# Two graph layers on one core: the order of loads, of one low part and of the chunk sums in stage 6

**Profile.** How to read it: one execution, slowest core, us unless ns; L and a number is a source line. 1 busy time by engine, 2 the same in 40 slices (tenths; PEclk the granted TensorE clock), 3 DMA queues, 4 the chain that set the end, 5 groups by cost and what they waited for, 6 DMA issues and landing times.

```text
span 473.0 us, 4941 instructions
## 1 busy us (share of the span) xinstructions
PE 439.5 (93%) x1724; PEld 285.4 (60%) x1724; DVE 357.9 (76%) x546; ACT 239.1 (51%) x314; POOL 39.2 (8%) x46
## 2 busy tenths in 40 slices
PE   4688999999999968999999999899999999999994
PEld 0022434443465544657786677678788888888873
DVE  0020437979699595979667879899999998999793
ACT  1000000003427026735457678868979788888871
POOL 1010101010200200011001110100011010101011
PEclk9559599999999989999999999999999999999999
DMA  8999999899994999999877877899999999997001
GB/s 338 418 417 418 421 420 419 325 427 391 423 411 155 386 422 381 398 422 422 362 256 290 323 283 292 339 335 353 364 379 374 398 362 406 359 412 279 22 1 45
DMA packets 24648, 161.43 MB, mean 341 GB/s; under 512 B 2864, under 2 KB 3376, under 8 KB 5552
## 3 DMA queue, kind: packets, MB, share of 16 engines
q1 hardware_dynamic: 23472, 159.15, 84.5%
q10 hardware_dynamic: 1152, 1.97, 1.1%
HBM read 159.01 MB, written 2.10 MB: 341 GB/s over the span
## 4 chain that ended last, share of the span: by engine, by line
PE 65%; DMA 13%; DVE 11%; SPq 5%; issue 3%; ACT 2%; POOL 0%; DVEq 0%; ACTq 0%; POOLq 0%
PE bank L859 21%; PE bank L875 13%; PE bank L877 13%; PE bank L876 13%; DMA blocks<-adj_in 7%; DVE low_blocks L591 5%; DMA blocks<-rows_in 5%; SPq L360 3%; DVE work L584 3%; PE bank L929 2%; PE bank L892 1%; PE bank L917 1%; ACT hi_a L431 1%; DVE low_early L591 1%; SPq L375 0%
## 5 line engine op out<-in xcount | busy, mean ns | idle before, releaser
L591 DVE TENSOR_TENSOR low_blocks<-blocks,hi_a 128x1024 fp32r<-128x1024 f32 x164 | 194.9, 1216 | 21.3 <-ACT hi_a L431 21.0
L431 ACT ACTIVATE hi_a<-blocks 128x1024 fp32r<-128x1024 f32 x164 | 164.5, 1051 | 37.9 <-PE bank L877 32.3
L875 PE MATMUL bank<-hi_a,hi_x 128*128 128x512 f32 x256 | 103.1, 403 | 2.3 <-DVE low_blocks L591 2.3
L876 PE MATMUL bank<-low_blocks,hi_x 128*128 128x512 f32 x256 | 99.7, 390 | 0.0
L877 PE MATMUL bank<-hi_a,lo_x 128*128 128x512 f32 x256 | 99.7, 390 | 0.0
L859 PE MATMUL bank<-blocks,scaled 128*128 128x512 f32 x200 | 91.1, 610 | 0.0
L859 PEld LDWEIGHTS bank<-blocks,scaled 128*128 128x128 f32 x200 | 38.8, 196 | 45.9 <-issue 45.2
L584 DVE TENSOR_TENSOR work<-work,blocks 128x2048 f32<-128x2048 f32 x23 | 52.6, 2288 | 7.2 <-DMA blocks<-adj_in 6.5
L875 PEld LDWEIGHTS bank<-hi_a,hi_x 128*128 128x128 f32 x256 | 48.1, 188 | 16.4 <-DVE low_blocks L591 5.9
L876 PEld LDWEIGHTS bank<-low_blocks,hi_x 128*128 128x128 f32 x256 | 48.1, 188 | 10.1 <-issue 1.0
L877 PEld LDWEIGHTS bank<-hi_a,lo_x 128*128 128x128 f32 x256 | 48.1, 188 | 10.1
(11 more groups left out here) (101 smaller groups left out, 381.5 us busy)
## 6 DMA issues: line engine op xcount, KB each, us to landing
blocks<-adj_in SPq DMA_DIRECT2D x120, 1024.0 KB, 5.7
early_blocks<-adj_in SPq DMA_DIRECT2D x12, 1024.0 KB, 16.3
staging_blocks<-adj_in SPq DMA_DIRECT2D x5, 1024.0 KB, 10.9
blocks<-rows_in SPq DMA_DIRECT2D x5, 1024.0 KB, 7.4
late_y_blocks<-adj_in SPq DMA_DIRECT2D x4, 1024.0 KB, 6.2
feat<-x_in SPq DMA_DIRECT2D x8, 256.0 KB, 13.1
out<-work ACTq DMA_DIRECT2D x7, 256.0 KB, 3.4
late_y_blocks<-rows_in SPq DMA_DIRECT2D x1, 1024.0 KB, 15.7
```

The costliest lines, as they stand in the source:

```text
L431: nc.scalar.activation(hi_a[:, half % NHI, :], slot_of(u.load.slot)[:, h * HALF:(h + 1) * HALF], ACT.Copy).then_inc(hi_ready, 1)
L591: nc.vector.tensor_tensor(low_of(u.load.slot)[:, here], slot_of(u.load.slot)[:, here], hi_a[:, half % NHI, :].bitcast(f32), ALU.subtract). ...
L875: nc.tensor.matmul(dst[:, :], hf, ha, start=start and kk == 0, stop=False)
L876: nc.tensor.matmul(dst[:, :], hf, la, start=False, stop=False)
```

**Timings so far.**

- time, median of 3 (lowest to highest): 476.42 us (473.76 to 481.33)
- profiled execution: 474.81 us, span 473.0 us
- TensorE busy: 439.5 us, 93%
- VectorE busy: 357.9 us, 76%
- ScalarE busy: 239.1 us, 51%
- DMA: mean 341 GB/s, 161.43 MB
- TensorE in 160 to 200 us / 200 to 240 us: 33.95 us busy / 40.00 us busy
- DMA share in 160 to 200 us / 200 to 240 us: 0.99 / 0.91
- row-sum matmuls of group 6 start (chain of waits): 201.67 us

**Computes.**

```python
def _L0_gnn_ref(X, A, W, b):
    A_hat = A + jnp.eye(A.shape[0], dtype=A.dtype)
    deg = jnp.sum(A_hat, axis=1)
    d = jnp.where(deg > 0, jax.lax.rsqrt(deg), 0.0)
    A_norm = d[:, None] * A_hat * d[None, :]
    return A_norm @ X @ W.T + b

def _L1_gnn_ref(x, adj, kernel, bias, beta):
    scale = jnp.reciprocal(jnp.sum(adj, axis=1) + beta)
    agg = adj @ x + beta[:, None] * x
    return scale[:, None] * agg @ kernel + bias

x = _layernorm(x + _L0_gnn_ref(x, adj, L0_gnn_W, L0_gnn_b), axis=-1)
x = _layernorm(x + _L1_gnn_ref(x, adj, L1_gnn_kernel, L1_gnn_bias, L1_gnn_beta), axis=-1)
```

**Modification.** VectorE makes the low part of the first pending split use of stage 6, (5,5), ahead of the add of the third load of that stage. In stage 6 the second loads of (5,1) and (5,0) stand behind (2,6) and (3,6), not in front of them. ScalarE sums a chunk before the use that lies six, not five, behind the use that had been passed when the chunk was issued; this holds in all stages.

```diff
--- before.py
+++ after.py
@@ -28,7 +28,7 @@
 
 
 CHAIN_AT = {1: (1, 1), 2: (1, 1), 3: (1, 1), 4: (3, 3), 5: (1, 2), 6: (1, 2)}
-ROWS_BEHIND = 5
+ROWS_BEHIND = 6
 SPLIT_AHEAD, LATE_Y_AHEAD = 3, 6
 DIAGONAL_AHEAD, BETA_AHEAD = 2, 6
 COPY_OUT = 2
@@ -118,7 +118,8 @@
     for t in range(FROM_ROWS):
         row = [Load(J, t, J, None if (J, t) in AGAIN else use_of[(J, t)]) for J in range(NP)]
         again = [Load(t - 1, I, None, use_of[(t - 1, I)]) for I in range(t - 1, -1, -1) if (t - 1, I) in AGAIN]
-        out.append(row[:2] + again + row[2:])
+        first = 2 if t <= WHOLE + 1 else 4
+        out.append(row[:first] + again + row[first:])
     chunks = [Load(None, I, chunk=c) for I in range(FROM_ROWS, NP) for c in range(2 * T)]
     for t, count in CHUNKS_IN.items():
         for n in range(count):
@@ -761,6 +762,11 @@
                         lo_use(u, 0)
                         lo_use(u, 1)
                     if l.degree_pos is not None:
+                        if t == FROM_ROWS - 1 and n == 2:
+                            for u in pending[:1]:
+                                lo_use(u, 0)
+                                lo_use(u, 1)
+                            pending = pending[1:]
                         degree(l)
                         if pending and not chain and pending[0].load.number <= l.number:
                             u = pending.pop(0)
```

**Outcome.** New time over old: 1.0069, so slower.

The changed kernel takes 479.33 us (median of 9 runs, 477.41 to 480.91) where the kernel before took 476.94 us beside it (9 runs, 473.76 to 481.33). The ratio is 1.0069, with a 95% interval of 1.0039 to 1.0098: 0.7% slower. The profiled span is 476.7 us where before it was 473.0 us, 3.7 us more.

A forecast was written before the change was run, and what follows sets the result against it. Stage 6 was taken as bound by arrivals, its end set by ScalarE's order and VectorE's fold. Up to 4.4 us carried on, perhaps a microsecond absorbed: 476.4 + 3 gives 479.4 us, range 472.0 to 483.5 us.

The forecast's parts named there:

- the 4.28 us wait of TensorE: Stage 6: TensorE waits 4.28 us behind VectorE's add of (2,6) and (5,5)'s low part; both reorderings were to remove this.
- The fold 2.7 us later: End of stage 6: add of (6,6) and diagonal follow (4,6)'s low part, so the fold ends near 204.3 us, 2.7 later.
- An idle time of some 5 us: End of stage 6: TensorE arrives early and idles some 5 us before its row sums, waiting for the fold.
- Slow matmuls behind it: After TensorE's idle time at the fold: first matmuls run slower, about 1.7 us in all, as after its present wait.
- perhaps a microsecond absorbed: Behind stage 6: TensorE is nearly always busy, so up to 4.4 us reach the end, less perhaps a microsecond.
- The step that missed: Stage 6: only the third chunk moves, behind (5,0); (4,6)'s high part stays at 191.6 us, its low part at about 192.7.
- The other side: Stage 6: (4,6)'s high part precedes the fourth chunk, the fold is not late, 4.28 and 1.7 us are kept: 470.5 us.

**Why the prediction was right, and where one step missed.**

**What ends stage 6.** The prediction held that the stage's end is set by a chain through three engines, not by the 4.28 us wait of TensorE that the change removes: the fourth chunk (the last transfer that ScalarE sums in this stage) lands, ScalarE sums it, ScalarE makes (4,6)'s high part, VectorE makes its low part, does the remaining adds and the fold, and TensorE's row sums wait for the fold. This was right. The 4.28 us wait did go, and the changed kernel was 0.69% slower (interval 0.39% to 0.98%). With the load order alone changed the wait was gone too, and the ratio to the kernel before was 1.0025 (0.9995 to 1.0055). Adding one thing to the changed kernel, that the fourth chunk is summed behind (4,6)'s high part, brought 472.71 us, a ratio of 0.9919 (0.9887 to 0.9951) to the kernel before, and a span 7.4 us under that of the changed kernel.

**The main cause of the loss.** It is the low part put in front. With it VectorE comes to (4,6)'s low part with two operations still undone: the add of (6,6), 2.28 us, and the diagonal, 0.69 us, moved behind the wait for (4,6)'s high part, where they can no longer fill idle time. VectorE idles 5.33 us at that wait, and the distance from that low part's start to the end of the fold is 11.75 us; with the low part taken out of the changed kernel again it is 8.7 us. With only the low part put in front of the add in the kernel before, the time was 479.55 us against 477.1, a ratio of 1.0075 (1.0037 to 1.0112), as much as with all three parts; with the two other parts and without it the ratio was 1.0012 (0.9971 to 1.0052). Between the last operations of the folds of stages 5 and 6 lie 49.27 and 49.74 us in the two kernels that have it and that sum the fourth chunk ahead of (4,6)'s high part, and 46.46 to 47.94 us in the four without it.

**The second part of the loss.** The changed kernel's whole blocks of stage 7 begin 3.73 us late, and the low part accounts for 1.96 us of that: this is what came back when it was taken out. The other 1.77 us stay with the new load order and the chunks six uses behind. There the fold is not late at all, but TensorE arrives early, idles 4.14 us, and then needs 6.12 us for the row sums and (5,6), where the kernel before needs 3.73 us. Neither part did this alone: with only the load order changed TensorE did not wait at that fold, and with only the chunks six uses behind it waited 1.76 us and stayed fast. No run differs from another in these slow matmuls alone, so their price is read from the traces, and the times do not resolve it.

**The sum.** The prediction had three steps for TensorE. The fold 2.7 us later: from the start of the last operation of one stage's fold to that of the next, the kernel before has 46.48 us (154.42 to 200.90) and the changed one 49.27 us (152.86 to 202.13), 2.79 us more; counted from the start of the span the fold was only 1.23 us later, for the reason told below. An idle time of some 5 us: 4.98 us. Slow matmuls behind it, 1.7 us: those of (5,6) took 4.50 us (204.60 to 209.10) instead of 2.81 us (202.56 to 205.37), 1.69 us more, at a granted clock of 0.50 (1.2 GHz) where before the change it was 1.00 (2.4 GHz). The Trainium skill, page "TensorE: Matmul & The Clock Gate", section "Wait — 56ns, not 53.3ns?", puts the start-to-start distance of back-to-back matmuls of 512 columns at 426.7 ns cold and 215.7 ns warm; the trace agrees on the first, with 0.43 us behind the wait, and shows 0.23 us elsewhere, a little above the second. From 2.7 and 1.7 the prediction had 4.4 us, and perhaps a microsecond absorbed; that leaves 3.4 us, and it added 3.

**The step that missed.** The prediction said that of the chunks only the third of stage 6 moves behind a high part, so (4,6)'s high part would be made at 191.6 us and the fold would end at 204.3 us. In fact it was made at 190.0 us and the fold ended at 202.8 us. The prediction had given the later chunk sums no effect ahead of stage 6. Six uses behind also acts in stage 5: ScalarE made (4,5)'s high part at 143.5 us, ahead of a chunk at 146.6 us, where before the high part came behind the chunk, at 147.48 us. These are ScalarE and the end of VectorE's fold in stage 5, first of the kernel before, then of the changed one:

```profile
145.57 1.92 ACT L436 ACTIVATE early_blocks<-early_blocks 128x2048 f32<-128x2048 f32 x1 [2.96 <-DMA early_blocks<-rows_in]
147.48 5.78 ACT L431 ACTIVATE hi_a<-blocks 128x1024 fp32r<-128x1024 f32 x6
154.42 0.69 DVE L602 TENSOR_TENSOR fold_f<-work 128x512 f32<-128x512 f32 x1
```

```profile
143.50 1.99 ACT L432 ACTIVATE hi_a<-blocks 128x1024 fp32r<-128x1024 f32 x2
146.61 1.92 ACT L437 ACTIVATE early_blocks<-early_blocks 128x2048 f32<-128x2048 f32 x1 [1.12 <-DMA early_blocks<-rows_in]
152.86 0.69 DVE L603 TENSOR_TENSOR fold_f<-work 128x512 f32<-128x512 f32 x1
```

The load of stage 6 that had waited in SyncE's queue behind VectorE's last add of stage 5 was issued at 151.6 us instead of 153.1, and that stage's fold came 1.56 us earlier. In the three kernels with six uses behind besides the changed one, its last operation started at 152.4 to 153.9 us, in the three with five (the kernel before among them) at 154.4 to 156.7 us. So the fold of stage 6 was 1.23 us late, not 2.7. In each of these kernels this is one profiled execution.

**What stood in for it.** The prediction had also left a term out: the eight row-sum matmuls themselves ran at the low clock, with 1.73 us from their start to the next matmul instead of 0.92, 0.81 us more. Then 1.23 + 0.81 + 1.69 = 3.73 us, which is the delay of stage 7's first whole block, and the span grew by 3.7 us: nothing was absorbed behind it. In all seven profiled executions of this case it is 267.6 to 267.8 us from there to the end. The predicted 479.4 us and the measured 479.33 us agree partly by chance, since the overstated delay of the fold made up for the term left out and for the microsecond that was thought absorbed. The medians grew by 2.4 us, from 476.94 to 479.33, less than the spans and less than the 3 us of the forecast: the profiled execution of the kernel before took 474.81 us, 2.1 us under its median, that of the changed kernel 478.64 us, 0.7 us under. The sum above explains these two executions.

**The other side.** The strongest way to a gain was said to be (4,6)'s high part ahead of the fourth chunk, with 470.5 us. It did not happen, since that chunk is due one use before (4,6) and would have to be due behind it; made to happen, with the chunk two uses later, it gave 472.71 us, with no wait for the fold. The whole blocks of stage 7 then begin at 201.62 us, 3.75 us earlier than in the kernel before and not 6, since TensorE still waits 2.39 us for (5,2)'s low part and loses some 1.6 us in slow matmuls behind that wait.

**What stays open.** In the kernels with only the low part in front and with only the load order changed, the fourth chunk took 9.0 and 9.1 us from issue to landing, in the others 7.4 to 8.1 us. It is not known why, nor whether it belongs to those changes; it makes up about 1.5 us of the delay of the fold in these two (4.2 and 3.7 us in all). It may be a matter of the single execution: the profiled one of the kernel before is among the shorter of its kernel (474.81 us of 473.76 to 481.33), the one with only the load order changed among the longer (479.03 us of 475.26 to 479.29), and no longer one of the kernel before was profiled. So the price of the low part alone is known only with its interval, 0.37% to 1.12%. That the load order alone costs nothing is the reading of an interval that reaches from 0.05% faster to 0.55% slower.

**What to carry to other kernels.**

When engines work in fixed orders, look for the wait that ends last in the stage and ask which of an engine's operations stand behind it: moving work in front of an early wait pushes other work behind a later one. A removed wait of TensorE is worth nothing while a chain through other engines fixes the next point where it must wait, and arriving early can cost, as the clock falls in the longer idle time. Here one operation of ScalarE, moved past the wait for a transfer, was worth more (7.4 us of span) than all that was reordered on the visible wait.

**What the runs showed of the hardware that was not expected.**

The length of a wait of TensorE did not alone tell whether the matmuls behind it were slow. After idle times of 4.98 and 4.14 us the row-sum group took 1.87 us; after 1.76 and 1.43 us it took 1.05 us, as without a wait. In between, waits of 2.26 us in the changed kernel and of 2.24 and 2.56 us with only the load order changed were followed by matmuls 0.43 us apart, with a granted clock of 0.50 to 0.53 over the first 3 us, while after 2.51 us in the kernel with only the low part in front the first matmul took 0.47 us and the next ones came 0.23 us apart, with a granted clock of 1.00, as after the 1.77 us wait of the kernel before.
